# Four buffers for the split halves, and a new order of the transposing transfers

**Profile.** One profiled execution on the slowest core, in us unless ns is written; L12 is line 12 of the kernel. 1 busy time (PEld: TensorE's weight loads), 2 busy tenths in 40 slices (PEclk: granted clock), 3 DMA queues, 4 the chain that ended last, 5 costly groups with the idle time before them and its releaser, 6 DMA issues. The chain is left out here.

```text
span 4534.6 us, 76231 instructions
## 1 busy us (share of the span) xinstructions
PE 3952.2 (87%) x22680; PEld 2471.8 (55%) x22680; DVE 2841.3 (63%) x2974; ACT 2635.9 (58%) x4464; POOL 2218.1 (49%) x1714
## 2 busy tenths in 40 slices
PE   7999999899788888888888888888888888888787
PEld 6787877688444444445444444444544444445332
DVE  2102021544577777677777767777777777776699
ACT  2011010444577777677776767767766677776697
POOL 5544543000355555455555555555555555555453
PEclk9999999899899999999999989999999999999899
DMA  4222221777777777787777787777778777776897
GB/s 135 71 86 83 70 79 51 269 292 286 222 148 150 149 145 152 169 162 155 145 152 145 152 175 153 151 147 149 151 156 180 143 145 150 149 151 131 296 348 257
DMA packets 1556582, 736.64 MB, mean 162 GB/s; under 512 B 1366768, under 2 KB 1415920, under 8 KB 1554160
## 3 DMA queue, kind: packets, MB, share of 16 engines
q1 hardware_dynamic: 1504944, 706.99, 67.6%
q10 hardware_dynamic: 51264, 25.18, 1.9%
HBM read 237.02 MB, written 159.39 MB: 87 GB/s over the span
## 5 line engine op out<-in xcount | busy, mean ns | idle before, releaser
L994 DVE TENSOR_REDUCE neg_max<-s_ps 128x1 f32<-128x1024 f32 x1024 | 1246.3, 1218 | 428.9 <-ACT t_probs L918 152.3
L748 PE MATMUL s_ps<-k_sb,q_in 64*128 64x512 f32 x6144 | 1012.9, 435 | 44.2 <-ACT probs L918 24.7
L1027 POOL CAST half_hi<-probs 128x1024 f16<-128x1024 f32 x384 | 398.3, 1037 | 1254.3 <-ACT probs L918 1168.1
L1030 POOL TENSOR_TENSOR half_lo<-probs,half_hi 128x1024 f16<-128x1024 f32 x384 | 821.8, 2140 | 43.6 <-DMA pt_lo<-half_lo 14.5
L821 PE MATMUL vt_ps<-pt_hi,v_sb 128*64 128x512 f16 x4096 | 642.4, 394 | 174.7 <-DVE pt_lo L959 172.1
L748 PEld LDWEIGHTS s_ps<-k_sb,q_in 64*128 64x128 f32 x6144 | 513.8, 190 | 450.5 <-issue 344.9
L918 ACT ACTIVATE t_probs<-s_ps,neg_max 128x1024 f32<-128x1024 f32 x384 | 426.7, 1111 | 140.1 <-DVE neg_max L994 139.6
L918 ACT ACTIVATE probs<-s_ps,shift 128x1024 f32<-128x1024 f32 x384 | 428.5, 1116 | 27.7
L333 DVE TENSOR_TENSOR k_lo<-t_ps,k_hi 128x512 fp32r<-128x512 f32 x32 | 22.1, 692 | 627.7 <-ACT k_hi L284 627.7
L821 PEld LDWEIGHTS vt_ps<-pt_hi,v_sb 128*64 128x64 f16 x4096 | 192.9, 111 | 406.9 <-DVE pt_lo L959 207.1
L959 DVE SCALAR_TENSOR_TENSOR pt_lo<-vt_ps,pt_hi 128x512 f16<-128x512 f32 x384 | 263.5, 686 | 236.4 <-ACT pt_hi L880 236.4
(11 more groups left out here) (105 smaller groups left out, 7162.1 us busy)
## 6 DMA issues: line engine op xcount, KB each, us to landing
q_scr<-q_sb SPq DMA_DIRECT2D x128, 512.0 KB, 2.9
q_in<-q_scr SPq DMA_DIRECT2D x128, 512.0 KB, 3.6
x_in<-x SPq DMA_DIRECT2D x63, 1024.0 KB, 7.8
p_scr<-proj SPq DMA_DIRECT2D x128, 256.0 KB, 2.3
p_in<-p_scr SPq DMA_DIRECT2D x32, 1024.0 KB, 7.3
out<-o SPq DMA_DIRECT2D x32, 1024.0 KB, 5.2
xq_in<-x SPq DMA_DIRECT2D x31, 1024.0 KB, 5.5
k_sb<-k_scr SPq DMA_DIRECT2D x16, 1024.0 KB, 6.7
```

What stands on the lines that cost most here:

```text
L748: return nc.tensor.matmul(slot(phase, p, k)[:, m * CH:(m + 1) * CH], q_in[own, p % 2, q_part, nt * P:(nt + 1) * P], k_sb[own, p, k_part, m ...
L994: nc.vector.tensor_reduce(neg_max[:, k % 4:k % 4 + 1], slot(phase, p, k)[:, :], AX.X, ALU.max, negate=True).then_inc(max_done, 1)
L1027: nc.gpsimd.tensor_copy(half_hi[:, buf, :], probs_at(p, k)).then_inc(half_hi_done[buf], 1)
L1030: nc.gpsimd.tensor_tensor(half_lo[:, buf, :], probs_at(p, k), half_hi[:, buf, :], ALU.subtract).then_inc(half_lo_done[buf], 1)
```

**Timings so far.**

| what | value |
|---|---|
| median of 3 runs (lowest, highest) | 4530.93 us (4529.93, 4539.39) |
| profiled execution, its own time | 4536.41 us |
| its span | 4534.6 us |
| mean granted TensorE clock | 0.966 |
| busy: PE, DVE, ACT, POOL | 87%, 63%, 58%, 49% |
| attention, first to last o_sb multiplication | 1219.3 to 4192.5 us |
| transposing transfers, issue to landing (median) | 3.4 us (high), 3.3 us (low), 640 of each |

**Task.**

```python
Q = conv(x, Wq, 1); K = conv(x, Wk, 2); V = conv(x, Wv, 2)
# per image and head: 4096 queries, 1024 keys, depth 64
attn = softmax(einsum('bhnd,bhmd->bhnm', Qh, Kh) * scale + bias)
out = einsum('bhnm,bhmd->bhnd', attn, Vh)
p = batch_norm(conv(out, Wproj, 1)) * bn_gamma + bn_beta
y = layer_norm_over_channels(x + p) * ln_gamma + ln_beta
```

**Change tried.** The split buffers and their four sets of semaphores become four instead of two, and the counts that are waited for follow. Room for them comes from a smaller table of factors, inv_fac, which GpSimd now reads broadcast. The exponential waits explicitly for the low part two moves back, which is the unit that last used its probs buffer, as before. The sync queue issued high and low of one unit next to each other, units 0, 1, 3 in the pass and 4, 6 in the next pass behind its query load; now it issues hi 0, lo 0, hi 1, hi 3, lo 1, lo 3, hi 4 in the pass and lo 4, hi 6, lo 6 in the next.

```diff
--- before.py
+++ after.py
@@ -537,7 +537,7 @@
     SLOTS, GROUP = 3, 3
     HM = MT // 2
     MOVED = {0: 0, 1: 1, 3: 2, 4: 3, 6: 4}
-    NM = len(MOVED)
+    NM, HB = len(MOVED), 4
     POOLED = {0: 0, 3: 1, 6: 2}
     TURNED = {2: 0, 7: 0, 5: 1}
     assert PU == 2 * NT and CT == 4 and (CHUNKS - 2) % GROUP == 0 and GROUP == SLOTS
@@ -561,14 +561,14 @@
         t_probs = sb("t_probs", [P, 2, NR])
         pt_hi = sb("pt_hi", [P, 2, 2, MT, CH], F16)
         pt_lo = sb("pt_lo", [P, 2, 2, MT, CH], F16)
-        half_hi = sb("half_hi", [P, 2, NR], F16)
-        half_lo = sb("half_lo", [P, 2, NR], F16)
+        half_hi = sb("half_hi", [P, HB, NR], F16)
+        half_lo = sb("half_lo", [P, HB, NR], F16)
         neg_max = sb("neg_max", [P, 4])
         shift = sb("shift", [P, len(POOLED)])
         log_scale = sb("log_scale", [P, 1])
         sums = sb("sums", [P, 2, NT, 2])
         inv = sb("inv", [P, NT, 2])
-        inv_fac = sb("inv_fac", [P, PU, DK])
+        inv_fac = sb("inv_fac", [P, PU])
         inv_wide = sb("inv_wide", [P, PU, DK])
         o_sb = sb("o_sb", [P, CH])
         o_hi = sb("o_hi", [P, 2 * CT - 1, CH], F32R)
@@ -597,10 +597,10 @@
         g_turned = sem("g_turned")
         gt_hi_done = sem("gt_hi_done")
         gt_lo_done = sem("gt_lo_done")
-        half_hi_done = [sem(f"half_hi_done{i}") for i in range(2)]
-        half_lo_done = [sem(f"half_lo_done{i}") for i in range(2)]
-        hi_moved = [sem(f"hi_moved{i}") for i in range(2)]
-        lo_moved = [sem(f"lo_moved{i}") for i in range(2)]
+        half_hi_done = [sem(f"half_hi_done{i}") for i in range(HB)]
+        half_lo_done = [sem(f"half_lo_done{i}") for i in range(HB)]
+        hi_moved = [sem(f"hi_moved{i}") for i in range(HB)]
+        lo_moved = [sem(f"lo_moved{i}") for i in range(HB)]
         splits = sem("splits")
         pv_sum = sem("pv_sum")
         inv_done = sem("inv_done")
@@ -627,15 +627,14 @@
         def o_slot(c, kt):
             return c % 2 * (CT - 1) + kt if kt < CT - 1 else 2 * (CT - 1)
 
-        def moved_at(c, p, k):
-
-            n = NM * p + MOVED[k]
-            return n % 2, NM * CP // 2 * c + n // 2
+        def moved_at(c, p, k, back=0):
+
+            n = NM * p + MOVED[k] - back
+            return n % HB, NM * CP // HB * c + n // HB
 
         def moved_by(c, p):
 
-            n = NM * p + NM
-            return NM * CP // 2 * c + (n + 1) // 2, NM * CP // 2 * c + n // 2
+            return [NM * CP // HB * c + (NM * p + NM + HB - 1 - buf) // HB for buf in range(HB)]
 
         def place(p, k, half=None):
 
@@ -671,13 +670,16 @@
                     sp.dma_start(v_sb[:, p], v_scr[b, p]).then_inc(v_landed[p], 16)
                     sp.dma_start(f_sb[:, p, :], f_scr[b]).then_inc(v_landed[p], 16)
 
-                def move(c, p, k):
+                def move_hi(c, p, k):
                     buf, before = moved_at(c, p, k)
                     wait(sp, pv_sum, CP * c + p - 1)
                     sp.sem_inc(loads, 1)
                     sp.wait_ge(half_hi_done[buf], before + 1)
                     sp.sem_inc(loads, 1)
                     sp.dma_start_transpose(pt_hi[place(p, k)], half_hi[:, buf, :]).then_inc(hi_moved[buf], 16)
+
+                def move_lo(c, p, k):
+                    buf, before = moved_at(c, p, k)
                     sp.wait_ge(half_lo_done[buf], before + 1)
                     sp.sem_inc(loads, 1)
                     sp.dma_start_transpose(pt_lo[place(p, k)], half_lo[:, buf, :]).then_inc(lo_moved[buf], 16)
@@ -698,8 +700,10 @@
                             else:
                                 sp.sem_inc(k_landed[kp], 16)
                         if there(pair - 1, PAIRS):
-                            for k in (4, 6):
-                                move(*pair_at(c, p, 1), k)
+                            c1, p1 = pair_at(c, p, 1)
+                            move_lo(c1, p1, 4)
+                            move_hi(c1, p1, 6)
+                            move_lo(c1, p1, 6)
                         if there(pair + 1, PAIRS):
                             vc, vp = (c, p + 1) if p + 1 < CP else (c + 1, 0)
                             if there(pair - 3, PAIRS):
@@ -715,8 +719,13 @@
                             sp.sem_inc(loads, 1)
                             sp.dma_start(p_scr[cc, mo], proj[:, :]).then_inc(proj_stored, 16)
                         if there(pair, PAIRS):
-                            for k in (0, 1, 3):
-                                move(c, p, k)
+                            move_hi(c, p, 0)
+                            move_lo(c, p, 0)
+                            move_hi(c, p, 1)
+                            move_hi(c, p, 3)
+                            move_lo(c, p, 1)
+                            move_lo(c, p, 3)
+                            move_hi(c, p, 4)
 
                 q_load(0, 0)
                 k_load(0, 0)
@@ -906,8 +915,9 @@
                                              bias=log_scale[:, :]).then_inc(shift_done, 1)
                         act.wait_ge(shift_done, len(POOLED) * pair + i + 1)
                     if k in MOVED:
-                        buf, before = moved_at(c, p, k)
-                        wait(act, half_lo_done[buf], before)
+                        buf, before = moved_at(c, p, k, 2)
+                        if there(NM * (CP * c + p) + MOVED[k] - 2, NM * PAIRS):
+                            act.wait_ge(half_lo_done[buf], before + 1)
                     elif k == 2:
                         wait(act, v_turned, 3 * pair)
                     elif k == 5:
@@ -1050,7 +1060,7 @@
                     nc.gpsimd.tensor_tensor(
                         inv_wide[:, :, :],
                         inv.rearrange("p t h -> p (t h)").unsqueeze(2).to_broadcast([P, PU, DK]),
-                        inv_fac[:, :, :], ALU.mult).then_inc(wide_done, 1)
+                        inv_fac[:, :].unsqueeze(2).to_broadcast([P, PU, DK]), ALU.mult).then_inc(wide_done, 1)
 
                 def chunk(c, phase):
                     for p in range(CP):
@@ -1067,7 +1077,7 @@
 
                 nc.gpsimd.memset(log_scale[:, :], math.log(P_SCALE)).then_inc(consts, 1)
                 for k in range(PU):
-                    nc.gpsimd.memset(inv_fac[:, k, :], P_SCALE if k in POOLED else 1.0).then_inc(consts, 1)
+                    nc.gpsimd.memset(inv_fac[:, k:k + 1], P_SCALE if k in POOLED else 1.0).then_inc(consts, 1)
                 pool.wait_ge(consts, PU + 1)
                 every_chunk(pool, chunk)
```

**After the run.** The kernel now needs 1.5% less time.

Timed again beside the changed kernel, the kernel before took 4534.89 us (median of 4, 4529.93 to 4539.39) and the changed one 4465.23 us (4463.67 to 4469.54): ratio 0.9848, 95% interval 0.9831 to 0.9865. Timed once more in other rounds the change had a ratio of 0.9875 (0.9859 to 0.9892). The gain is 1.2 to 1.5%, some 60 to 70 us.

The account below looks back on a forecast made before the run. It took ScalarE's waits for turned parts to lengthen attention passes: 55.7 us at ratio 1.4 gives up to 80 us, less a third for a busier DMA, 53 us. Forecast 4478 us, range 4435 to 4520.

Parts of the forecast that it names:

- ScalarE's waits for a turned part set the long passes: Attention: ScalarE waits for the DMA to turn a buffer's last part, delaying everything behind it; four buffers remove 55.7 us.
- each microsecond of ScalarE's waits costs 1.4 us, 80 us in all: Attention: in the pass shown 3.19 us of wait went with 4.6 us extra length, so up to 80 us gain.
- a third of it is lost again: Attention's disturbed stretch: shorter passes push DMA share from 0.81 to about 0.9, TensorE sometimes waits for landings; 53 us left.
- the new order helps by starting unit 6's parts one transfer earlier: Start of a pass: unit 4's high part leaves the crowd, so unit 6's parts, needed last, start earlier; no size given.
- unit 1's low part behind unit 3's high part costs nothing: Transfer queue in attention: unit 1's low part queues behind unit 3's high part, but nothing needs it before the next pass.
- The way to a slower time: Every attention pass: bunched transfers of units 3, 1, 3, 4 make TensorE wait 0.5 us more, near 4550 us; slower 0.07.

**Why the prediction was right, and where it was off.**

The main cause of the measured outcome is the number of buffers. With four buffers and the transfers in their old order the kernel took 4477.23 and, timed again, 4470.53 us, ratios 0.9872 and 0.9871; with both parts 0.9848 and 0.9875. With two buffers and the new order it took 4606.38 us, 76 us more than before, and the smaller table alone changed nothing that can be measured (ratio 0.9998). With four buffers ScalarE's 55.7 us and GpSimd's 100.7 us of waiting for a turned part are gone from the profile. A pass below is one pair of heads, from one o_sb multiplication to the next.

- That ScalarE's waits for a turned part set the long passes, and that four buffers take them away: right. A pass with a load of keys took 27.04 us with ScalarE idle for 3.19 us before, and one took 22.80 us with four buffers and no such wait. TensorE's waits for the last turned block fell from 172.1 to 114.6 us.
- GpSimd's 100.7 us of such waits were not in the forecast, and leaving them out was right as far as the trace of the kernel before shows. The two passes in which GpSimd alone waited more than half a microsecond (2.29 and 2.53 us) took 22.37 and 22.09 us, no more than a calm pass, and one in which ScalarE alone waited, 1.04 us, took 24.00 us. A straight line through 114 passes (without the first four, the last and every 12th) gives 1.28 us of length for each microsecond of ScalarE's waits and 0.04 us for each of GpSimd's. No run took away the waits of one engine alone.
- That each microsecond of ScalarE's waits costs 1.4 us, 80 us in all: about right. The stretch of attention lost 69.5 us, 1.25 for each microsecond of the 55.7 us; without the 4.0 us that every 12th pass got longer it is 1.32. Why a wait costs more than itself is in part open. TensorE's busy time in attention fell by 36.6 us for the same work (2573.97 to 2537.40 us), as fewer matmuls ran at the lower clock; no run held the clock, so what that is worth in time is not shown.
- That a third of it is lost again, because shorter passes keep the DMA busier and TensorE then waits for landings: the term that was mis-sized. The DMA share did rise as forecast, from 0.82 to 0.90 over the same eight passes at a change of image, and to 1.08 in the pass of 22.80 us. But TensorE's waits for a landing rose only from 2.5 to 10.4 us, and the loss was some 10 us of the 80, not 27. So the forecast of 53 us less was 17 us short of the first measurement (4534.89 to 4465.23 us; 4478 was forecast) and 7 us short of the second (4529.4 to 4469.61 us).
- That the new order helps by starting unit 6's parts one transfer earlier: no gain in time was found. The landings do come earlier for the product (TensorE waits for them 10.4 us in place of 31.4 us), but in the same rounds the kernels with four buffers ended at 4469.61 us with the new order and 4470.53 us with the old one. In the profiled executions what the new order gains in the passes around the loads (12 to 23 us) is partly lost at every 12th pass (7 to 12 us). The intervals leave room for some 10 us. The sum had no term for the order, so the forecast time did not rest on it.
- That unit 1's low part behind unit 3's high part costs nothing: right with four buffers only. With two it made VectorE wait 1.9 us in each of 127 passes, 239.4 us in total, and the kernel ended 76 us slower, although ScalarE's waits for a turned part had fallen from 55.7 to 7.0 us. The new order needs the buffers.
- The prediction took the disturbances as one kind. There were two: the loads of keys and values at the three changes of image (the kernel before without those loads took 4491.47 us, 38 us less), and, without any load, 20 passes above 23 us, where four buffers brought 24.6 us. What makes transfers late in those 20 stays open. The first four passes too went from about 22.2 to 20.2 us each, 7.9 us in all; ScalarE and GpSimd had waited for transfers in each of them.
- The way to a slower time, bunched transfers that delay each pass by 0.5 us, did not happen: the 101 ordinary passes went from 22.77 to 22.53 us on average.

**What to carry to other kernels.**

Where an in-order engine refills a buffer that a transfer must first have emptied, look at single passes, not at the average: here 41 waits of ScalarE, 1.4 us on average and the longest where other loads share the queue, cost about 1.25 times their sum. A wait of another engine that has slack cost nothing that could be seen, though its total was larger. More buffers absorb such jitter even where the transfers get no faster (3.3 to 3.4 us from issue to landing before and after), and in attention the granted clock rose from 0.98 to 0.99. An order of issue by readiness must be checked against what each engine does next in program order: a part that is ready early and sent late cost nothing here with four buffers, and a wait in each pass with two.

**What the runs showed that was not expected.**

With four buffers the DMA moved 218 GB/s in a pass with a load, against 185 GB/s in the disturbed pass of before, while single transfers took as long to issue (4.19 against 4.08 us).

Every 12th pass takes 26 to 32 us in all kernels, with two buffers or four. They fall where the engines' loops over three chunks branch, and ScalarE's list there has waits that nothing in the profile releases (after; total us, times, longest us):

```profile
ACT pt_hi L889 <- issue: 27.7, 7, 6.3
```

Against 22.5 us a pass, the eight cost 47 us after (226.8 - 180). No run took the branch away, so this cause is argued, not shown; the loss is now larger than what the loads cost before (38 us).
